# First layers of three experts in Strassen's way, gated outputs added into the output by DMAs

## The diff under test

In m2, m1 and ml1 a group of 2 x 2 blocks (256 output features by 1024 tokens, the 1024 input features in two halves) was eight block products of four matmuls. It is now seven, in the Winograd form of Strassen's scheme. Four sums of blocks of h (`hsum`) are made by VectorE once a quarter, in expert 0's first part. Four sums of the weight blocks (T1 to T4) are made by VectorE in the ring in quarter 0, stored to DRAM, and in quarters 1 to 3 loaded ready, seven units of 128 KB to a group. P1, P6, P7 and P4 pile up in one bank, P5 and P3 in another, P2 has a third; ScalarE copies the bank after P1, P5 and P6 into `held`, VectorE adds the banks to these copies, and ScalarE takes the sums, and the bank after P4, out with bias and function. P4 of a group is issued behind P5 of the next.

The accumulator acc and its load are gone. x1 is stored straight into the output, each gated tile (times its column too) is made in one of four buffers `gtmp`, and a DMA of GpSimd's queue adds it in DRAM: 96 tiles of 256 KB a quarter. For c2, ml2 part 0 and gen ScalarE applies column and bias and VectorE multiplies by the gate row. gen now comes behind ml2 part 0. The norms of expert 2 move from the steps of m1 and ml1 to those of c2 and ml2.

```diff
+UNIT = 512
+RING = 32
+NLOAD = 12
...
+SPLIT = {"m2": 4, "m1": 8, "ml1": 16}
+B12, B11, B22, B21, T1, T2, T3, T4 = range(8)
...
-    x1_sc = nc.dram_tensor("x1_sc", [8, 128, 4096], F32, kind="Internal").ap()
+    split_sc = {nm: nc.dram_tensor(nm + "_split", [n, 128, 7 * UNIT], BF16, kind="Internal").ap()
+                for nm, n in SPLIT.items()}
...
+        held = spare[:, 4096:7168].rearrange("p (r t) -> p r t", t=512)
+        hsum = acc16[:, 0:8192].rearrange("p (i kc t) -> p i kc t", i=4, t=512)
+        gtmp = spare[:, 7168:9216].rearrange("p (r t) -> p r t", t=512)
...
+        def put_in_ring(key):
+
+            q, nm, _ = key
+            n = 4 if nm not in SPLIT else 7 if q else 8
+            if cursor[1] + n > RING:
+                cursor[1] = 0
+            u = cursor[1]
+            place[key] = cursor[0], u
+            displaced[key] = sorted({k for k in holder[u:u + n] if k is not None},
+                                    key=lambda k: place[k][0])
+            holder[u:u + n] = [key] * n
+            cursor[0] += 1
+            cursor[1] += n
+            loads.append(key)
+
         def wview(key, n):
...
+            def split_weights(key):
+
+                weights(key, 256)
+                if key[0] == 0:
+                    t.wait_ge(S["dve"], C.at("dve", (key[1], "split", key[2], T4)))
...
+                def split_project(nm, part, groups, stats):
+
+                    first = part * groups
+                    turn["F"] = 3
+                    low, high = hbuf[:, 0:4], hbuf[:, 4:8]
+                    for g in range(groups):
+                        key = (q, nm, part, g)
+                        slot = (q, nm, first + g)
+                        split_weights(slot)
+                        bank = g % 2
+
+                        def seven(name, p, block, moving, start, slot=slot, key=key):
+                            w = wunit(slot, block)
+                            for k in range(4):
+                                m = t.matmul(p[:], w[:, k * 128:(k + 1) * 128], moving[:, k, :],
+                                             start=start and k == 0, stop=k == 3,
+                                             skip_group_check=True)
+                            m.then_inc(S["mm"], C.sig("mm", key + (name,)))
+
+                        pz = claim(bank, key + ("z",))
+                        frees[bank] = "act", (q, nm, part, 2 * g + 1, 1)
+                        seven("P1", pz, B11, low[:, :, half(0)], True)
+                        if g == 0:
+                            t.wait_ge(S["dve"], C.at("dve", (q, "hsum", 3)))
+                        pv = claim(2, key + ("v",))
+                        frees[2] = "dve", key + ("C12",)
+                        seven("P5", pv, T1, hsum[:, 0], True)
+                        finish_late()
+                        t.wait_ge(S["act"], C.at("act", key + ("p1",)))
+                        seven("P6", pz, T2, hsum[:, 1], False)
+                        t.wait_ge(S["act"], C.at("act", key + ("p5",)))
+                        seven("P3", pv, B22, hsum[:, 3], False)
+                        pw = claim(3, key + ("w",))
+                        frees[3] = "dve", key + ("C11",)
+                        seven("P2", pw, B21, high[:, :, half(0)], True)
+                        stats(g)
+                        t.wait_ge(S["act"], C.at("act", key + ("u2",)))
+                        seven("P7", pz, T3, hsum[:, 2], False)
+
+                        def last(seven=seven, pz=pz, key=key, slot=slot):
+                            t.wait_ge(S["dve"], C.at("dve", key + ("C22",)))
+                            seven("P4", pz, T4, high[:, :, half(1)], False)
+                            release(slot)
+
+                        late.append(last)
+
+                def stats_of(nm, ahead):
+                    def stats(g):
+                        if 0 <= g + ahead <= 3:
+                            norm_stat(nm, g + ahead)
+                    return stats
+
+                split_project("m2", 0, 4, stats_of("n1", -2))
+                split_project("m1", 0, 8, stats_of("n1", 2))
                 out_stage("c2", 0, ("act", "m1"))
...
-                project("ml1", 16, hbuf, "act", 0, last_stat("n2"))
+                def last_stat(g):
+                    if g == 0:
+                        norm_stat("n2", 3)
+
+                split_project("ml1", 0, 8, last_stat)
+                out_stage("ml2", 0, ("act", "ml1"))
                 t.wait_ge(S["dve"], C.at("dve", (q, "n2", "out", 7, 1)))
-                project("gen", 8, z, "dve", 0, nothing)
-                out_stage("ml2", 0, ("act", "ml1"))
-                project("ml1", 16, hbuf, "act", 8, nothing)
+                project("gen", 8, z, "act", 0, nothing)
+                split_project("ml1", 1, 8, nothing)
                 out_stage("ml2", 1, ("act", "ml1"))
 
             for q in range(NQ):
...
+                def out_biased(nm, e):
+
+                    for fc in range(8):
+                        for n in range(2):
+                            key = (q, nm, 0, fc, n)
+                            tile = free_tile(s, key)
+                            s.wait_ge(S["mm"], C.at("mm", key))
+                            s.activation(tile, P[bank_of[key]][:], AF.Identity,
+                                         bias=dcols[:, DC_BIAS[e] + fc:DC_BIAS[e] + fc + 1],
+                                         scale=dcols[:, DC_GB + fc:DC_GB + fc + 1]).then_inc(
+                                S["act"], sig(key))
...
+                def split_evac(nm, part, groups, out, func, bias, means_at):
+
+                    def hold(g, name, product, bank, tile):
+                        key = (q, nm, part, g)
+                        s.wait_ge(S["mm"], C.at("mm", key + (product,)))
+                        s.activation(held[:, 3 * (g % 2) + tile, :], P[bank_of[key + (bank,)]][:],
+                                     AF.Copy).then_inc(S["act"], sig(key + (name,)))
+
+                    def summed(g, name, tile, c, n):
+                        s.wait_ge(S["dve"], C.at("dve", (q, nm, part, g, name)))
+                        s.activation(out[:, c, half(n)], held[:, 3 * (g % 2) + tile, :], func,
+                                     bias=bias(c)).then_inc(S["act"], sig((q, nm, part, c, n)))
+
+                    def second_half(g):
+                        summed(g, "C22", 1, 2 * g, 1)
+                        key = (q, nm, part, g)
+                        s.wait_ge(S["mm"], C.at("mm", key + ("P4",)))
+                        s.activation(out[:, 2 * g + 1, half(1)], P[bank_of[key + ("z",)]][:], func,
+                                     bias=bias(2 * g + 1)).then_inc(
+                            S["act"], sig((q, nm, part, 2 * g + 1, 1)))
+
+                    for g in range(groups):
+                        hold(g, "p1", "P1", "z", 0)
+                        hold(g, "p5", "P5", "v", 1)
+                        for late in waiting:
+                            late()
+                        waiting.clear()
+                        hold(g, "u2", "P6", "z", 2)
+                        summed(g, "C12", 2, 2 * g, 0)
+                        summed(g, "C11", 0, 2 * g + 1, 0)
+                        if g in means_at:
+                            means(*means_at[g])
+                        waiting.append(lambda g=g: second_half(g))
...
-                    key, g, fc, n = waiting.pop()
-                    done(key)
-                    v.scalar_tensor_tensor(acc[:, fc, half(n)], gtmp[:, g, :],
-                                           dcols[:, DC_GB + fc:DC_GB + fc + 1], acc[:, fc, half(n)],
-                                           ALU.mult, ALU.add).then_inc(
...
+                    if biased:
+                        v.wait_ge(S["act"], C.at("act", key))
+                    else:
+                        tile = free_tile(v, key)
+                        v.wait_ge(S["mm"], C.at("mm", key))
+                    if (e, n) not in seen:
+                        seen.add((e, n))
                         v.wait_ge(S["act"], C.at("act", (q, "grow", e, n)))
-                    if turn["gate"] >= 2:
-                        done((q, "gtmp", g, turn["gate"] - 2))
-                    if bias is None:
-                        v.tensor_mul(gtmp[:, g, :], P[bank_of[key]][:], grow[:, e, half(n)]).then_inc(
-                            S["dve"], sig(key))
+                    if biased:
+                        tile = gtmp[:, out_tile(key) % 4, :]
+                        v.tensor_mul(tile, tile, grow[:, e, half(n)]).then_inc(
+                            S["dve"], sig(key + ("out",)))
                     else:
-                        v.scalar_tensor_tensor(gtmp[:, g, :], P[bank_of[key]][:],
-                                               vecs[:, bias, fc:fc + 1], grow[:, e, half(n)],
-                                               ALU.add, ALU.mult).then_inc(S["dve"], sig(key))
-                    if waiting:
```

(177 more changed lines are left out.)

258 lines of the change are left out of this document (138 added, 120 removed).

## What the kernel has to compute

```python
h = _layernorm(x) * (1 + ca) + sa
x = x + ga * attention(h)
h = _layernorm(x) * (1 + cb) + sb
rw, sel = top_k(router(h), 2); rw = softmax(rw)
e0 = silu(h @ sw_w1) * (h @ sw_w3) @ sw_w2
sym = ((h @ me_eq_w + me_eq_b) @ me_wv + me_bv) @ me_wo + me_bo
e1 = gelu(sym @ me_c1w + me_c1b) @ me_c2w + me_c2b
syn = h @ ce_syn_w + ce_syn_b
attn = (syn @ ce_wv + ce_bv) @ ce_wo + ce_bo
h2 = _layernorm(syn + attn)
h2 = _layernorm(h2 + relu(h2 @ ce_f1w + ce_f1b) @ ce_f2w + ce_f2b)
e2 = h2 @ ce_gen_w + ce_gen_b
e3 = gelu(h @ ml_w1 + ml_b1) @ ml_w2 + ml_b2
x = x + gb * (rw[..., None] * gathered(e0, e1, e2, e3)).sum()
```

## The kernel as it stood

| | before |
|---|---|
| time, median of 3 runs | 4146.12 us (4142.71 to 4722.94) |
| span of the profiled execution (core 4, the slowest) | 4142.8 us |
| the run that it answers to, among the three | 4142.71 us |
| TensorE busy | 3995.9 us, 96%, 20052 matmuls |
| VectorE busy | 1361.1 us, 33% |
| ScalarE busy | 1118.3 us, 27% |
| DMA queue of the weights (q0) | 318.81 MB, 42.9% of 16 engines |
| spans of the 8 cores | 4107.5 to 4142.8 us |

### Its profile

One profiled execution on the slowest core, in us unless ns is written; L12 is line 12 of the kernel. 1 busy time (PEld: TensorE's weight loads), 2 busy tenths in 40 slices (PEclk: granted clock), 3 DMA queues, 4 the chain that ended last, 5 costly groups with the idle time before them and its releaser, 6 DMA issues.

```text
span 4142.8 us, 54432 instructions; the slowest of 8 cores (4107.5 to 4142.8 us)
## 1 busy us (share of the span) xinstructions
PE 3995.9 (96%) x20052; PEld 1843.5 (44%) x20052; DVE 1361.1 (33%) x2601; ACT 1118.3 (27%) x1724; POOL 314.7 (8%) x598
## 2 busy tenths in 40 slices
PE   4969999999999999999999999999999999999999
PEld 2435444444444444444444444444444444444444
DVE  1313234253141325253142325253134223231342
ACT  2334323232222223232231223233230120032301
POOL 1000100000000000000000000000000000000000
PEclk8989999999999999999999999999999999999999
DMA  9775754534455545434444645433444644334443
GB/s 189 136 153 115 167 90 112 86 108 77 73 96 94 150 82 122 82 107 76 73 76 97 173 82 122 83 102 74 77 74 77 160 87 74 82 72 77 76 77 76
DMA packets 120876, 414.98 MB, mean 100 GB/s; under 512 B 11561, under 2 KB 20141, under 8 KB 117934
## 3 DMA queue, kind: packets, MB, share of 16 engines
q0 software_dynamic: 85536, 318.81, 42.9%
q1 hardware_dynamic: 32256, 83.89, 5.9%
q10 hardware_dynamic: 2830, 8.81, 0.7%
HBM read 637.97 MB, written 50.33 MB: 166 GB/s over the span
## 4 chain that ended last, share of the span: by engine, by line
PE 94%; DMA 5%; issue 0%; POOL 0%; DVE 0%; ACT 0%; DVEq 0%; POOLq 0%; ACTq 0%
PE p L279 53%; PE p L574 27%; PE p L643 5%; PE p L409 5%; DMA wring<-wv 2%; PE p L289 1%; PE p L288 1%; PE p L363 1%; DMA wring<-qT 1%; DMA wring<-eqT 1%; DMA wring<-m_sc 0%; DMA m_sc<-hbuf 0%; DMA wring<-cwo 0%; DMA wring<-w 0%; PE p L439 0%
## 5 line engine op out<-in xcount | busy, mean ns | idle before, releaser
L279 PE MATMUL p<-hbuf,wring 128*128 128x512 bf16 x7680 | 1693.7, 381 | 25.8 <-DMA wring<-w 23.4
L279 PEld LDWEIGHTS p<-hbuf,wring 128*128 128x128 bf16 x7680 | 749.3, 98 | 935.1 <-issue 47.5
L574 PE MATMUL p<-u,wring 128*128 128x512 bf16 x5120 | 1115.2, 379 | 0.0
L574 PEld LDWEIGHTS p<-u,wring 128*128 128x128 bf16 x5120 | 500.2, 98 | 604.9
L827 ACT ACTIVATE u<-p,vecs_s 128x512 bf16<-128x512 f32 x384 | 262.6, 687 | 925.5 <-PE p L279 925.5
L1258 DVE TENSOR_TENSOR u<-stmp,p 128x512 bf16<-128x512 bf16 x256 | 176.0, 688 | 785.7 <-PE p L279 703.7
L851 ACT ACTIVATE stmp<-p 128x512 bf16<-128x512 f32 x256 | 152.8, 597 | 733.3 <-PE p L279 718.1
L279 PE MATMUL p<-xz,wring 128*128 128x512 bf16 x1536 | 332.8, 379 | 0.0
L1141 DVE TENSOR_TENSOR gtmp<-p,grow 128x512 f32<-128x512 f32 x192 | 132.8, 692 | 534.3 <-PE p L574 530.4
L1144 DVE SCALAR_TENSOR_TENSOR gtmp<-p,vecs_s,grow 128x512 f32<-128x512 f32 x192 | 144.2, 751 | 467.7 <-PE p L574 354.4
L1123 DVE SCALAR_TENSOR_TENSOR acc<-gtmp,dcols,acc 128x512 f32<-128x512 f32 x384 | 283.3, 743 | 0.0
(11 more groups left out here) (157 smaller groups left out, 2204.9 us busy)
## 6 DMA issues: line engine op xcount, KB each, us to landing
wring<-w POOLq DMA_DIRECT2D x192, 512.0 KB, 7.2
wring<-ml POOLq DMA_DIRECT2D x128, 512.0 KB, 5.2
wring<-m_sc POOLq DMA_DIRECT2D x80, 512.0 KB, 3.7
wring<-f POOLq DMA_DIRECT2D x64, 512.0 KB, 5.2
wring<-c POOLq DMA_DIRECT2D x40, 512.0 KB, 5.3
xz<-x_fm SPq DMA_DIRECT2D x32, 512.0 KB, 7.0
wring<-wv POOLq DMA_DIRECT2D x32, 512.0 KB, 11.7
x_sc<-xz SPq DMA_DIRECT2D x8, 2048.0 KB, 7.5
```

The costliest lines, as they stand in the source:

```text
L279: m = t.matmul(p[:, cols], lhs(k), rhs(k), start=k == 0, stop=k == n - 1)
L574: m = t.matmul(p[:], w[:, k, :], u[:, k, half(n)], start=k == 0, stop=k == 15)
```

## Expected

The prediction took TensorE to bound the kernel in the expert stages. 4146 us less 96 us of matmuls gave 4050; adding 8 (sums of h), 12 (gen's buffers) and 5 (late weights) gave 4075 us, range 4045 to 4130.

## Measured

The edit cost 0.72% of the run time.

The changed kernel takes 4171.02 us (median of 6 runs, 4164.62 to 4601.95) against 4146.15 us: ratio 1.0072, 95% interval 1.0047 to 1.0098, so some 30 us slower, where 96 us of matmuls were taken out. (The ratios here compare executions in which neither die ran at a lowered clock; the 4601.95 us is not one of these.)

A forecast was written before the change was run, and what follows sets the result against it.

The forecast's parts named there:

- 25 us paid back: Whole kernel: costs not wholly hidden, 8 us for sums of h, 12 for gen's buffers, 5 for late weights.
- the price of the additions: In gen: four buffers multiplied, issued, added in DRAM and landed, slower than tiles come; 3 us a quarter, 12 us.
- the sum: Whole kernel: 4050 us after the removed matmuls, plus 8, 12 and 5 us, gives 4075 us.
- 112 matmuls a quarter go, 96 us, all on the path: In m2, m1 and ml1: 4 of every 32 matmuls go, 448 in four quarters at 0.215 us, 96 us.
- ScalarE and VectorE keep up with the seven products: Per 6.0 us group: ScalarE's seven passes take 4.8 us, VectorE three additions of 0.69 us; both fit.
- The sums of h in one burst hold up the gating of u, 2 us a quarter: VectorE's four sums, 6.7 us in one burst, delay gating of u, whose banks cover some 5 us.
- In gen four buffers turn in 7 to 9 us against 6.9, 3 us a quarter: In gen: a tile every 1.7 us; the buffer's turn assumes a 512 KB load landing in 5.2 us.
- Late weights cost 5 us: Transfers: split groups ask twice the weight rate, with additions beside it; 5 us in all.
- The other side: Output stages: 384 additions fill DMA engines, weights come late, 192 us lost, 4242 us; chance 0.07 for slower by over 2%.

## Looking back

### Why the prediction was wrong

The prediction was 4075 us, 96 us of matmuls saved and 25 us paid back; the kernel takes 4171 us. The main cause is the way the gated tiles reach the output. With the 384 additions left out the kernel took 0.9861 of the time before, with them 1.0072: they cost 87 us, nine tenths of what the seven products save. The term that failed is therefore the price of the additions, 12 us in the sum. By the spans of the profiled executions (medians of the cores) 122 us were paid back and not 25: 87 for the additions, 25 for two orders of the program that the sum did not have (with the additions out), 10 for the rest.

- *112 matmuls a quarter go, 96 us, all on the path.* Right. m2 and m1 took 302.7 us for 346.4, ml1's first part 197.4 for 225.6. With the additions out and two orders of the program changed the kernel took 0.9781 of the time before, 91 us less.
- *ScalarE and VectorE keep up with the seven products.* Right: m2, m1 and ml1's first part have the same lengths in every kernel of this study, additions or not.
- *The sums of h in one burst hold up the gating of u, 2 us a quarter.* Nearly right in size, wrong in place. The four operations took 1.22 us each, 4.8 us together and not 6.7. TensorE waited 1.7 us behind them in each of the first three quarters, with additions and without, but for squares in the woven attention that VectorE makes next, and not for the gating. In the last quarter, which has no attention woven in, expert 0's first part took 118.1 us before and after. So 5 us, where the sum had 8.
- *In gen four buffers turn in 7 to 9 us against 6.9, 3 us a quarter.* (gen is expert 2's last product, the stage in which tiles for the output come fastest; behind it come the second parts of ml1 and ml2, expert 3's two products.) This is the step that failed, with the right mechanism and a wrong size, and with its consequences left out. The price of an addition was taken from a load of 512 KB that lands in 5.2 us. An addition of 256 KB took 6.7 to 7.7 us in gen of quarter 0, and the round 9.6 to 10.6 us. gen lost 19 us in four quarters, not 12. Then the tiles still in the banks held up ml1's second part, which lost 27.6 us; with gen's additions cut to one row it had them all back (201.8 us for 229.0). ml2's second part and the end lost 20 us more. In the first three quarters its additions landed after 12.4 to 13.9 us in the median, the rest of the round comes on top, and four buffers allow 13.8 us there; that is half of it. The other half is the end: the last tile has to be added after the last matmul, and the span ended 11.6 us behind it and not 1.5. c2, expert 1's output, lost 4.6 us, as a norm that TensorE waits for stands in VectorE's program behind tiles that wait for a buffer. And waits cost more than their length: with the additions TensorE had matmuls in work for 50.8 us at a granted clock of 0.50, without them for 16.8, an estimated 17 of the 87 us. None of this was in the sum.
- *Late weights cost 5 us.* Not seen. TensorE waited 18.7 us for expert 0's weights, before 23.4 us. Loading four of seven units of every split group in quarters 1 to 3 brought nothing (1.01 of the time before). The Trainium skill, "DMA: Bandwidth & Descriptors", "Issuing engines are not separate DMA queues", says that DMAs started by the scalar, sync or gpsimd engine run on the same 16 engines and interleave. The traces agree: SyncE's loads of x landed in 12.5 us in the median with additions and in 5.9 us without.
- *What the prediction did not look for.* Two orders in the diff. VectorE waited 27.8 us for the store of m1 ahead of quarter 0, and TensorE 20.7 us behind it; and the stores of ml1's last eight groups of weights stood behind the loads of x, so that TensorE waited 9.4 us for a group. With additions out, moving both took the stretches from 190.7 to 172.0 and from 56.5 to 48.3 us and the ratio from 0.9861 to 0.9781, 33 us. With additions in place, moving the first alone mended its stretch (192.9 to 170.1 us) but not the ratio, 1.0074; where it went is open.
- *The other side: additions fill the DMA engines, and weights come late at every pair of output tiles.* The engines did fill, share 1.04 in ml2's first part. But that stretch lost nothing, 224.5 us with additions and without. Full engines did not stop TensorE by themselves. Where they were full, the round was longer: in ml2's second part additions landed after 12.4 to 13.9 us in the median at a share of 1.03 to 1.04, and after 4.3 us in the last quarter, where the share was 0.69. Time was lost where the round came out longer than four tiles' pace, and where other work stood behind a tile without a buffer.

Adding in DRAM is itself the larger half: with stores in place of additions, same tiles, waits and queue, the kernel took 0.9924 of the time before, so 61 of the 87 us come with adding instead of storing (the longer issue and the smaller packets included), and 26 us with the transfers as such; 11 of these are the end of the kernel. A kernel with more than four buffers, the most direct trial of the round against the tiles' pace, was not run. The same page of the Trainium skill has in its section "SWDGE vs HWDGE vs iDMA" that accumulating transfers are issued from GpSimd only, so by that page another engine's queue would not take them; no run here tried one.

### What to carry to other kernels

A result that leaves an engine's accumulator for DMAs gets a round: taken out, gated, issued, added, landed. Set its length, with the landing of an addition and not that of a load, against buffers times the pace of the fastest stage that feeds it, and look at the stage behind that one too, since full banks are handed on. Take the landing from a stage in which as much else is loaded: here the same addition landed after 4.3 or after some 13 us. And when a buffer gets a second use, put the wait for its first right ahead of the first new write: in an engine that works in order, a wait placed earlier holds up all the work woven behind it.

### What the runs showed of the hardware that was not expected

- An addition into DRAM of a 256 KB tile took GpSimd 0.85 us to issue (a store 0.54 us), went in packets of 2 KB of 215 ns (a store in packets of 4 KB), and in gen landed after 6.7 us in the median where a store landed after 3.8 us; over all stages of the slowest core the median was 8.7 us and the longest 24.5 us.
- A DMA share of 1.0 need not cost anything: in ml2's first part it was 1.04 with TensorE busy for 56.00 of 56.00 us; a share above 1 says that packets overlap in this count. But landings were longer there: 12.4 to 13.9 us for an addition in ml2's second part at 1.03 to 1.04, 4.3 us at 0.69.
- In expert 0's first part a wait of 20.7 us, and in ml1's second part one of 9.4 us, were each followed by matmuls at the 1.2 GHz level: 4.68 us for 16 matmuls after the first, which take 3.62 us at full clock; after the second the granted clock stayed at 0.50 for another 4.2 us (1334.0 to 1344.2 us, with the wait's end at 1340.0). From expert 0's first matmul to the end TensorE had matmuls in work for 50.8 us at 0.50 (median of the cores), in the kernel before for 13.8 us.
